# The experts' first layer as float32r products, with the eight experts of a stage in one stream

**Profile.** The page is one execution under the profiler, slowest core; times in us unless marked ns, Lnnn a source line. Parts: engine busy times, 40 slices in busy tenths (PEclk is TensorE's granted clock), DMA queues, the critical chain, the costliest instruction groups (busy, mean ns, idle before and its releaser), DMA issues.

```text
span 2388.6 us, 45830 instructions
## 1 busy us (share of the span) xinstructions
PE 2216.5 (93%) x16032; PEld 1563.8 (65%) x16032; DVE 1549.2 (65%) x3060; ACT 1546.6 (65%) x3721; POOL 1712.2 (72%) x1702
## 2 busy tenths in 40 slices
PE   4489759999999999999999999999999999995996
PEld 4367536666666666666666666766666667664675
DVE  7534336777777777777777777777777777764343
ACT  4222147787777777777777777778787878773221
POOL 5734557777878778787877787878787878774344
PEclk9999869999999999999999999999999999998998
DMA  8354211212112121212121212121212121211431
GB/s 261 104 191 158 82 49 37 67 39 65 55 53 63 45 63 51 66 45 63 45 63 45 64 53 67 41 67 41 67 48 65 49 67 41 63 41 40 142 127 64
DMA packets 99379, 170.73 MB, mean 71 GB/s; under 512 B 17360, under 2 KB 35152, under 8 KB 98832
## 3 DMA queue, kind: packets, MB, share of 16 engines
q1 hardware_dynamic: 88912, 144.59, 18.9%
q0 software_dynamic: 10240, 23.22, 2.8%
HBM read 36.38 MB, written 47.48 MB: 35 GB/s over the span
## 4 chain that ended last, share of the span: by engine, by line
PE 86%; POOL 3%; DVE 2%; ACT 2%; issue 1%; DMA 1%; SPq 0%; DVEq 0%; ACTq 0%; POOLq 0%
PE ps L933 19%; PE ps L918 19%; PE ps L905 18%; PE ps L890 7%; PE ps L821 6%; PE ps L834 6%; PE ps L954 5%; PE ps L946 3%; POOL ql L505 1%; PE ps L809 1%; PE ps L867 1%; PE ps L782 1%; POOL slot_rows L463 1%; PE ps L872 1%; ACT probs L660 1%
## 5 line engine op out<-in xcount | busy, mean ns | idle before, releaser
L1258 DVE TENSOR_REDUCE negmax<-ps 128x2 f32<-128x1024 f32 x512 | 613.9, 1219 | 255.3 <-PE ps L905 253.7
L660 ACT ACTIVATE probs<-ps,negmax 128x512 f32<-128x512 f32 x1024 | 696.7, 688 | 86.1 <-DVE negmax L1258 81.2
L918 PE MATMUL ps<-ident,probs 128*128 128x128 f32 x4096 | 541.9, 276 | 4.8 <-DVE x L1291 2.2
L918 PEld LDWEIGHTS ps<-ident,probs 128*128 128x128 f32 x4096 | 460.1, 141 | 95.7 <-ACT arena L668 50.1
L491 POOL TENSOR_TENSOR qk<-rope_t,rope 128x512 f32<-128x512 f32 x256 | 327.7, 1283 | 262.6 <-ACT rope_t L646 240.4
L933 PE MATMUL ps<-arena,ckv 128*64 128x256 f32 x4096 | 498.6, 386 | 0.9 <-DVE arena L1265 0.9
L1265 DVE COPY arena<-ps 128x512 f32<-128x512 f32 x512 | 352.5, 689 | 97.6 <-PE ps L918 96.4
L933 PEld LDWEIGHTS ps<-arena,ckv 128*64 128x64 f32 x4096 | 271.6, 137 | 154.4 <-issue 42.6
L505 POOL TENSOR_TENSOR ql<-qk,qh 128x512 fp32r<-128x512 f32 x256 | 327.1, 1299 | 51.9 <-ACT qh L653 51.5
L500 POOL TENSOR_TENSOR qk<-qk,rope_t 128x512 f32<-128x512 f32 x256 | 327.3, 1278 | 36.7
L668 ACT COPY arena<-ps 128x512 f32<-128x512 f32 x512 | 303.3, 592 | 76.6 <-PE ps L918 76.6
(11 more groups left out here) (135 smaller groups left out, 2670.8 us busy)
## 6 DMA issues: line engine op xcount, KB each, us to landing
rope_t<-rope_t SPq DMA_DIRECT2D x512, 128.0 KB, 2.1
stack<-parts SPq DMA_DIRECT2D x64, 256.0 KB, 4.1
slot_rows<-zeros SPq DMA_DIRECT2D x8, 1290.0 KB, 8.3
arena<-slot_rows SPq DMA_DIRECT2D x16, 516.0 KB, 5.3
slot_rows<-zeros SPq DMA_DIRECT2D x1, 5200.0 KB, 21.7
arena<-slot_rows SPq DMA_DIRECT2D x16, 260.0 KB, 4.0
expert_rows<-zeros SPq DMA_DIRECT2D x16, 256.0 KB
w1s<-in_w SPq DMA_DIRECT2D x16, 256.0 KB, 4.4
```

What stands on the lines that cost most here:

```text
L660: act.activation(probs[:, v % 2 * 2 + h, :], ps[:, S_BANK + v % 2 * 2 + h, :], ACT.Exp, bias=negmax[:, v % 2, h:h + 1], accum_out=den[:, p ...
L918: last = pe.transpose(ps[:, T_BANK + h, c * P:(c + 1) * P], probs[:, v % 2 * 2 + h, c * P:(c + 1) * P], ident[:, :])
L1258: nc.vector.tensor_reduce(negmax[:, v % 2, :], ps[:, S_BANK + v % 2 * 2:S_BANK + v % 2 * 2 + 2, :], AX, ALU.max, negate=True).then_inc(a_m ...
```

**Starting point.**

| | before |
|---|---|
| time, median of 3 runs | 2389.83 us (2388.48 to 2391.01) |
| the profiled execution, time | 2390.38 us |
| its span in the profile | 2388.6 us |
| TensorE matmuls busy | 2216.5 us (93%) |
| VectorE busy | 1549.2 us (65%) |
| ScalarE busy | 1546.6 us (65%) |
| POOL busy | 1712.2 us (72%) |
| share of the chain that ended last: TensorE | 86% |
| share of that chain: first layer (L821), second layer (L834) | 6%, 6% |
| 122 to 200 us (first expert stage): TensorE, VectorE, ScalarE, POOL busy of 78 us | 74.50, 30.18, 20.96, 28.87 us |

**Task.**

```
x = x + 0.5 * ffn(layernorm(x))
x = x + attention(layernorm(x))          # 16 heads, latent width 64, output with its own residual
x = x + 0.5 * ffn(layernorm(x))

def ffn(h):                              # T = 8192 rows, E = 8 experts, D = 128, F = 512
    probs = softmax(h @ gate_w.T + gate_b); idx, top_prob = argmax(probs), max(probs)
    pos   = place of the row among the rows of its expert; keep = pos < 1280
    buf[idx, pos] = h * keep             # 8 x 1280 x 128
    hdn   = relu(buf[e] @ w1[e] + b1[e]) # 1280 x 512 for each expert
    eout  = hdn @ w2[e] + b2[e]          # 1280 x 128 for each expert
    return eout[idx, pos] * (top_prob * keep)
```

**Patch.**

- The first layer uses float32r. ScalarE copies the transposed rows out of PSUM as float32r (the high part), and VectorE subtracts that from the float32 value for the low part. VectorE splits each expert's `w1` in the same way, in two operations of 128x512. TensorE then sums three products for each slice: high by high, low weights by high rows, high weights by low rows. The parts lie in `qh` and `ql`, which attention uses otherwise.
- The 24 chunks of a stage run as one stream: transposes of q, second layer of q-2, first layer of q, without a break between pairs of experts.
- VectorE waits for the stores of the expert two before, directly on the DMA's semaphore; POOL no longer waits in each expert, and `kept` is gone.
- The weights of the first two experts are loaded ahead: before the stage's wait for the scattered rows, and for the second stage during attention.

```diff
@@ -312,8 +313,15 @@
+            def weights(f, e):
+                sp.dma_start(w1s[:, e % 2, :], w1_d[:, e * FF:(e + 1) * FF]).then_inc(f.w1[e % 2], 16)
+                sp.dma_start(w2s[:, e % 2, :, :], w2_d[:, e * FF:(e + 1) * FF].rearrange(
+                    "p (c d) -> p c d", d=D)).then_inc(f.w2[e % 2], 16)
             def ffn_dma(f, scattered, zeroed=None):
+                for e in range(2) if f.width == RESID else ():
+                    weights(f, e)
                 for par, k in scattered:
@@ -330,10 +338,9 @@
                         rows(0)
-                        sp.dma_start(w1s[:, par, :], w1_d[:, bass.ds(e * FF, FF)]).then_inc(f.w1[par], 16)
+                        if e >= 2:
+                            weights(f, e)
                         rows(1)
-                        sp.dma_start(w2s[:, par, :, :], w2_d[:, bass.ds(e * FF, FF)].rearrange(
-                            "p (c d) -> p c d", d=D)).then_inc(f.w2[par], 16)
                         rows(2)
@@ -351,7 +358,8 @@
-            sp.wait_ge(ffn[0].kept, EXP + 2)
+            for par in range(2):
+                sp.wait_ge(ffn[0].stored[par], EXP // 2 * 16 * XT)
             load_y(0)
@@ -378,6 +386,8 @@
                     swap(n + 1)
+                if n in (2, 3):
+                    weights(ffn[1], n - 2)
                 if c == 0 and b < BATCH - 1:
@@ -476,8 +486,8 @@
                                     rows_out[par][:, j, :], None).then_inc(f.stored[par], 16)
-                        pool.wait_ge(f.stored[par], i * (16 * XT) + 16 * XT)
-                        pool.sem_inc(f.kept, 1)
+                for par in range(2):
+                    pool.wait_ge(f.stored[par], EXP // 2 * 16 * XT)
@@ -622,20 +632,17 @@
             def experts(f):
-                for i in range(EXP // 2):
-                    for par in range(2):
-                        for c, (t0, w) in enumerate(CHUNKS):
-                            q = (i * 2 + par) * len(CHUNKS) + c
-                            k = (par * len(CHUNKS) + c) % 2
-                            act.wait_ge(f.tr, q + 1)
-                            act.copy(xT[:, k, 0:w * P], ps[:, k, 0:w * P]).then_inc(f.trc, 1)
-                            for h in range(0, FC, 2):
-                                act.wait_ge(f.h, q * FC + (h + 1))
-                                alone(act)
-                                act.activation(hid[k][:, h, 0:w * P], ps[:, 2 + h, 0:w * P], ACT.Relu,
-                                               bias=b1[:, bass.ds((i * 2 + par) * FC + h, 1)]).then_inc(f.hs, 1)
+                for q in range(EXP * len(CHUNKS)):
+                    e, c = divmod(q, len(CHUNKS))
+                    w = CHUNKS[c][1]
+                    act.wait_ge(f.tr, q + 1)
+                    act.copy(qh[:, 0, q % 2, 0:w * P], ps[:, q % 2, 0:w * P]).then_inc(f.trc, 1)
+                    for h in range(0, FC, 2):
+                        act.wait_ge(f.h, q * FC + (h + 1))
+                        act.activation(hid[q % 2][:, h, 0:w * P], ps[:, 2 + h, 0:w * P], ACT.Relu,
+                                       bias=b1[:, e * FC + h:e * FC + h + 1]).then_inc(f.hs, 1)
@@ -802,28 +809,36 @@
-                def transposes(q, par, c):
+                def transposes(q):
+                    e, c = divmod(q, len(CHUNKS))
                     t0, w = CHUNKS[c]
-                    k = (par * len(CHUNKS) + c) % 2
+                    pe.wait_ge(f.rows[e % 2][c], e // 2 * 16 + 16)
                     for j in range(w):
-                        last = pe.transpose(ps[:, k, j * P:(j + 1) * P], f.rows_in[par][:, t0 + j, 0:D], ident[:, :])
+                        last = pe.transpose(ps[:, q % 2, j * P:(j + 1) * P], f.rows_in[e % 2][:, t0 + j, 0:D],
+                                            ident[:, :])
                     last.then_inc(f.tr, 1)
-                def hidden(q, par, c):
-                    t0, w = CHUNKS[c]
-                    k = (par * len(CHUNKS) + c) % 2
+                def hidden(q):
+                    e, c = divmod(q, len(CHUNKS))
+                    w = CHUNKS[c][1]
+                    if c == 0:
+                        pe.wait_ge(f.w1_split, e * 2 + 2)
-                    pe.wait_ge(f.trc, q + 1)
+                    pe.wait_ge(f.trl, q + 1)
                     for h in range(FC):
-                        pe.matmul(ps[:, 2 + h, 0:w * P], w1s[:, par, h * P:(h + 1) * P], xT[:, k, 0:w * P],
-                                  start=True, stop=True).then_inc(f.h, 1)
-                def rows(q, par, c):
-                    t0, w = CHUNKS[c]
-                    k = (par * len(CHUNKS) + c) % 2
+                        for t, (part, low) in enumerate(((0, 0), (1, 0), (0, 1))):
+                            last = pe.matmul(ps[:, 2 + h, 0:w * P], ql[:, e % 2, part, h * P:(h + 1) * P],
+                                             qh[:, low, q % 2, 0:w * P], start=(t == 0), stop=(t == 2))
+                        last.then_inc(f.h, 1)
+                def rows(q):
+                    e, c = divmod(q, len(CHUNKS))
+                    w = CHUNKS[c][1]
+                    if c == 0:
+                        pe.wait_ge(f.w2[e % 2], e // 2 * 16 + 16)
@@ -831,28 +846,17 @@
                         for h in range(FC):
-                            last = pe.matmul(ps[:, 6 + k, j * P:(j + 1) * P], hid[k][:, h, j * P:(j + 1) * P],
-                                             w2s[:, par, h, :], start=(h == 0), stop=(h == FC - 1))
+                            last = pe.matmul(ps[:, 6 + q % 2, j * P:(j + 1) * P], hid[q % 2][:, h, j * P:(j + 1) * P],
+                                             w2s[:, e % 2, h, :], start=(h == 0), stop=(h == FC - 1))
                     last.then_inc(f.y, 1)
-                for i in range(EXP // 2):
-                    n = 2 * len(CHUNKS)
-                    for c in range(n + 2):
-                        if c < n:
-                            par = c // len(CHUNKS)
-                            q = i * n + c
-                            pe.wait_ge(f.rows[par][c % len(CHUNKS)], i * 16 + 16)
-                            transposes(q, par, c % len(CHUNKS))
-                        if c >= 2:
-                            if (c - 2) % len(CHUNKS) == 0:
-                                pe.wait_ge(f.w2[(c - 2) // len(CHUNKS)], i * 16 + 16)
-                            rows(i * n + (c - 2), (c - 2) // len(CHUNKS), (c - 2) % len(CHUNKS))
-                        if c < n:
-                            if c % len(CHUNKS) == 0:
-                                pe.wait_ge(f.w1[par], i * 16 + 16)
-                            hidden(q, par, c % len(CHUNKS))
+                for q in range(EXP * len(CHUNKS) + 2):
+                    if q < EXP * len(CHUNKS):
+                        transposes(q)
+                    if q >= 2:
+                        rows(q - 2)
+                    if q < EXP * len(CHUNKS):
+                        hidden(q)
@@ -1177,57 +1181,76 @@
             def experts(f):
                 dve.sem_inc(f.yv, 2)
-                dve.sem_inc(f.kept, 2)
                 dve.sem_inc(f.out, 2 * len(CHUNKS))
-                for i in range(EXP // 2):
-                    n = 2 * len(CHUNKS)
-                    def rows(c):
...
-                            dve.wait_ge(f.kept, e + 1)
...
-                    for c in range(n + 2):
...
-                            rows(c - 2)
...
+                def split(e):
+                    if e >= 2:
+                        dve.wait_ge(f.h, (e - 1) * len(CHUNKS) * FC)
+                    dve.wait_ge(f.w1[e % 2], e // 2 * 16 + 16)
+                    V.tensor_copy(ql[:, e % 2, 0, :], w1s[:, e % 2, :]).then_inc(f.w1_split, 1)
+                    dve.wait_ge(f.w1_split, e * 2 + 1)
+                    V.tensor_tensor(ql[:, e % 2, 1, :], w1s[:, e % 2, :], ql[:, e % 2, 0, :].bitcast(F32), ALU.subtract
+                                    ).then_inc(f.w1_split, 1)
+                def lows(q, w):
+                    dve.wait_ge(f.trc, q + 1)
+                    V.tensor_tensor(qh[:, 1, q % 2, 0:w * P], ps[:, q % 2, 0:w * P],
+                                    qh[:, 0, q % 2, 0:w * P].bitcast(F32), ALU.subtract).then_inc(f.trl, 1)
+                def rows(q):
+                    e, cc = divmod(q, len(CHUNKS))
+                    t0, w = CHUNKS[cc]
+                    par = e % 2
+                    if cc == 0 and e >= 2:
+                        dve.wait_ge(f.stored[par], e // 2 * 16 * XT)
+                    dve.wait_ge(f.y, q + 1)
+                    V.tensor_tensor(
+                        rows_out[par][:, t0:t0 + w, :],
+                        ps[:, 6 + q % 2, 0:w * D].rearrange("p (j d) -> p j d", d=D),
+                        b2[:, e * D:(e + 1) * D].rearrange("p (o d) -> p o d", o=1).to_broadcast([P, w, D]),
+                        ALU.add).then_inc(f.yv, 1)
...
+                    dve.wait_ge(f.yv, q + 3)
+                    for j in range(t0, t0 + w):
```

(44 more changed lines are left out.)

**Predicted.** TensorE was taken to bound the two expert stages. Savings of 21 us (first layer) and 10 us (seams), less 3 us for VectorE, made 28 us less: 2361 us, 8 times in 10 between 2347 and 2374.

**Outcome.** Run time went down by 1.5%.

The changed kernel takes 2354.47 us (median of 4 runs, 2353.17 to 2355.77) beside 2390.39 us for the kernel before: a ratio of 0.9851 with a 95% interval of 0.9834 to 0.9868, 35.9 us less. A second comparison, on the chip of the last experiment, gave 2352.33 us and 0.9846 (0.9829 to 0.9862). The first four experiments ran on a chip where the kernel before took 2387.43 us, so their ratios compare better than their times: at a ratio of 0.9851 the changed kernel would take 2351.9 us there.

The account below looks back on a forecast made before the run.

Parts of the forecast that it names:

- The first layer's products: First layer on TensorE: twelve float32r products, 2.9 us a full chunk, 1.55 a short one, saving 21 us over 16 experts.
- The seams: Between pairs of experts: one stream removes TensorE's waits for copied chunks, six inner seams of 1.6 us or more, 10 us.
- VectorE's new work: Low parts and weight splits, some 3.2 us an expert, mostly hidden; 0.2 us an expert given back after short chunks, 3 us.
- Stores awaited by VectorE instead of POOL: Wait for stored rows in the expert stages, moved from POOL to VectorE: off the path, no time counted.
- The strongest other side: Expert stages: products stay at 0.29 us, losing 10 us, VectorE half exposed, 25 us; about 2415 us, no separate chance given.

Follow-up runs that it names:

- the last experiment: Changed kernel with each chunk's low part made twice on VectorE, the copy unread: 2365.73 us, beside 2352.33 us for the changed kernel on the same chip.
- The first four experiments: Changed kernel with float32 products (2374.3 us), with float32r in pairs of experts (2372.38), with first weights loaded late (2365.52), with POOL waiting for stores as before (2355.72).

**Why the prediction was right, and where its terms were off.**

The measured outcome is 2354.5 us, 35.9 off 2390 (ratio 0.9851), beside a forecast of 2361 and a range of 2347 to 2374 us. The main cause is the time that TensorE needs for the two expert stages, which it nearly fills: together they went from 320.5 to 284.4 us, by cheaper first layers and by fewer waits. Two parts of the change make it, and they support each other. With the single stream but float32 products the kernel took 2374.3 us, 13.1 us less than the kernel before on the same chip; with float32r products but the old pairs 2372.4 us, 15.1 less; together they give more than the sum. A third part, the earlier loads, keeps the new products from a loss at each stage's start: without it the kernel took 2365.5 us.

- **The first layer's products.** The forecast put a float32r product in a stream at 0.24 us for 512 columns and 0.13 us for 256, against a float32 first layer of 3.44 and 1.73 us a chunk. The trace shows 2.84 / 12 = 0.237 us and 1.52 / 12 = 0.127 us. This step held. Its sum, 21 us over 16 experts, was somewhat low: an expert in the stream took 18.63 us with float32 and 16.98 with float32r, 26.4 us in all. Of the 1.65 us an expert, 2 x 0.60 + 0.21 are in the first layer as counted from start to start, and 3 x 0.08 in the second layers, two full ones (3.49 instead of 3.57 us) and a short one (1.71 instead of 1.79), when a float32r product follows them; where another second layer follows, a full one still takes 3.57. How the 0.08 us is shared between the two layers is open: the first float32r product of a chunk takes 0.32 us from start to start and each later one 0.23, so the first has 0.09 us more, about as much as the second layer ahead of it has less. The Trainium skill, "FP8 and Floating Point Precision", section "TensorE Precision Notes", gives true FP32 four passes through the array; the trace agrees, with 3.44 / 4 = 0.86 us for a float32 product of 512 columns and 0.237 for a float32r one, 3.6 times. By the Trainium skill's four passes, three products would take 0.75 of the time, which is an estimate. The chunk's first layer went to 2.84 / 3.44 = 0.83, and to 0.80 if the 0.08 us at its border is counted with it.
- **The seams.** The forecast gave 10 us for six seams between pairs. In the old form a seam cost 39.25 - 2 x 18.63 = 1.99 us, 11.9 us for six: two waits of 0.77 us, and 0.23 us more for each of the two first layers behind a wait (3.67 instead of 3.44 us), which the forecast had only as "or somewhat more". The stream with float32 products made the stages 13.4 us shorter; the other 1.4 us lie in the first chunk of each stage, whose first layer took 5.07 and 5.97 us instead of 6.17 and 6.24. This step held.
- **The seams and the products depend on each other**, which the forecast didn't price. With float32r, the first two chunks behind a seam wait for a copy and for VectorE's low part, 1.49 us each instead of 0.77. Pairs with float32r had stages 20.1 us longer than the stream, 3.35 us a seam. So without the stream the new products give back about 8 us (20.1 - 11.9), beside 6 x 1.44 = 8.6 by the waits.
- **VectorE's new work.** The forecast gave back 3 us for it, at the chunks after a short one. The amount came out right by luck, as the place was wrong: within the stream TensorE never waited for VectorE, and the only waits were two of 1.5 us at the start of each stage, 3.0 instead of 1.5 us a stage. That VectorE is close behind was right, though the closest place is not the chunk after the short one. Its low part ended 0.20 us before it was needed at an expert's second chunk and 0.69 us before at the first, and making it twice cost 13.4 us (2365.7 beside 2352.3).
- **The earlier loads** were left out of the sum as if they carried nothing. They carry much, because of the split: with the first two experts' weights loaded where they were before, the kernel took 2365.5 us, 13.7 more than the changed kernel's ratio gives on that chip, and the stages of its profiled execution 17.1 us more. TensorE then waited 10.6 us at the start of the first stage, for VectorE splits the second expert's weights ahead of the first low part. A term that the change itself makes critical, and then takes away, cancels in the total, and so the total didn't show the omission.
- **Stores awaited by VectorE instead of POOL** were called off the path. Inside the stages that held: with POOL waiting again the kernel took 2355.7 us, while POOL waited 24.6 us in the first stage and TensorE 3.0, as in the changed kernel. At the end of the first stage it did not: POOL's last store came 2.7 us later, and with it the start of attention, 23.7 instead of 21.0 us behind the stage. In the kernel before, slower and with POOL waiting, that distance was 20.65 us, so this part too only keeps off a loss. It shows in the profiled executions; the intervals of the times (0.985 to 0.9883 and 0.9834 to 0.9868) overlap.
- **The strongest other side**, 2415 us by products that keep 0.29 us each and a VectorE exposed at half, failed in both halves: 0.237 us in the stream, and no exposed time in it. The 0.29 us was the mean of a pair of 0.34 and 0.24 us, where the first product follows other work and the second a product of its own kind.

The terms, put together: 26.4 (products, with the 0.08 us at their borders) + 11.9 (seams) - 3.0 (starts) = 35.3 us, beside 36.1 measured in the stages and 35.9 in the time. The forecast's 28 us is 7.3 below this sum, 5.4 by the products and 1.9 by the seams.

**What to carry to other kernels.**

Three float32r products in place of a float32 one took 0.83 of its time here, and they lengthen the chain that feeds a chunk by one VectorE operation; so look first for each place where the pipeline drains and fills, and take those away in the same change. An operation that prepares weights turns their load from a detail into part of the start: put the load ahead of the last wait. To prepare only the first piece before the first product should help too, which no run here tried. A helper engine that is busy for 63% of a stage can still be 0.2 us from the path; read the margin at the chunk that has the least of TensorE's work ahead of it, not the share.

**What the runs showed of the hardware.**

- A 256 KB weight load issued among the row loads and the zeroing of slots at a stage's start landed 9 us after its issue (123.04 to 132.09 us), at a DMA share of 1.05 in the stretch from 130 to 134 us; the median of such a load on the page of the changed kernel is 3.6 us.
- The first chunk of a stage is slower, down to about half the speed: its twelve float32r products took 5.46 us in the first stage of the changed kernel, 4.94 in its second stage, and 2.98 and 2.97 in the next chunks. In the second stage of the changed kernel the granted clock reads 0.50 (1.2 of 2.4 GHz) from 2192 to 2198 us, behind 14.57 us without matmuls, and 0.92 in the next 6 us. In the first stage it reads 1.00 at once, though the products were as slow, so there the durations say more than the granted clock of the profile.
- The rise of the clock can be taken back. With VectorE making each low part twice, TensorE waited 2.09 instead of 1.49 us ahead of each of the first two chunks, and the granted clock was 0.58 from 134 to 138 us, at a cost of 1.6 us. In the second stage of that execution it read 1.00 from 2207 to 2209 us, while TensorE waited, and 0.50 from 2210 to 2213, while it worked. The second chunk took 4.58 and 4.59 us there, and 3.00 or less at the starts of the changed kernel and its repeat. The Trainium skill, "TensorE: Matmul & The Clock Gate", section "What's actually happening", says that the gate follows how busy the array has been of late; the trace agrees in direction, with 1.00 in that stretch without the longer waits.
- The idle time in brackets is too small behind a matmul whose end is modelled: with the low part made twice the row says 0.30 us, while from start to start the wait cost 0.54.
